# Layer norm statistics and first accumulations moved from VectorE to ScalarE in a fused decoder layer, with the order of the work redone

### What does this kernel compute?

```python
x = x + mamba(layernorm(x))                       # selective scan
x = x + cross_attention(ctx, layernorm(x), mask)  # 8 heads
x = x + moe(layernorm(x))                         # shared expert + top 1 of 8 routed experts

def layernorm(x, eps=1e-5):
    return (x - mean(x)) / sqrt(var(x) + eps)

# mamba: dt, B, C come from x_conv = silu(conv(x @ W_in)); 512 channels, 16 states
h   = exp(dt_t * A) * h + (dt_t * x_t) * B_t
y_t = sum over the 16 states of (h * C_t)

# routing: one expert for each token
top_id  = argmax(x @ gate_w);  score = sigmoid(max(x @ gate_w))
routed  = expert[top_id](x * score)               # silu(g) * u @ down, 512 wide
```

### Which lines change?

The mean and the variance of the second and third layer norm are made by ScalarE passes that sum (steps `m2`, `v2`, `m3`, `v3`) instead of by `bn_stats` and `bn_aggr` on VectorE. The first of the 16 accumulations of each block (a product with `C`, no addition) is made by ScalarE. The attention mask row is made by GpSimd. The routing of a group uses eight operations with a scalar for each partition instead of three wide ones. The weights of the experts are issued by SyncE at another slot. All slot tables are new.

```diff
 SP_SLOT
-  ("xs", 0): 3, ("base", 0): 4, ("oh", 0): 54
+  ("base", 0): 14, ("xs", 0): 35, ("oh", 0): 77
...
+            loads_at = UNITS + min(SP_SLOT[step] for step in (("xs", 0), ("base", 0), ("oh", 0)))
             for slot in range(FIRST_SLOT, LAST_SLOT):
-                if slot == UNITS + ACC_LAG:
+                if slot == loads_at:
                     sp.wait_ge(S["acc_done"], UNITS)
                     wait_full(sp, "o", 1, GROUPS - 2)
                     for dst, src in last_loads:
                         sp.dma_start(dst, src).then_inc(S["last_loaded"], 16)
...
+                elif name in ("m1", "m2", "m3"):        # ScalarE
+                    which = int(name[1])
...
+                    src, unused = norm_buffers(which, part)
+                    nc.scalar.activation(unused, src, ACT.Copy, accum_out=m.small[f"sum{which}"][:, part:part + 1]
+                                         ).then_inc(S[f"sum{which}"], 1)
+                elif name in ("v1", "v2", "v3"):
+                    which = int(name[1])
                     if part == 0:
+                        act.wait_ge(S[f"neg_mean{which}"], g + 1)
+                    src, unused = norm_buffers(which, part)
+                    nc.scalar.activation(unused, src, ACT.Square, bias=m.small[f"neg_mean{which}"][:, part:part + 1],
+                                         accum_out=m.small[f"ssq{which}"][:, part:part + 1]).then_inc(S[f"ssq{which}"], 1)
...
+                i = slot - ACC_LAG                      # ScalarE
+                if 0 <= i < UNITS and i % SLOTS < KI:
+                    g, b = i // SLOTS, i % KI
+                    act.wait_ge(S["hT_ready"], i + 1)
+                    wait_read(act, "ct", 0, g)
+                    wait_full(act, "y", KI - 1, g - 1)
+                    nc.scalar.activation(m.acc[:, b, :], m.hT[i % HT_BANKS][:], ACT.Copy, scale=m.c_tok[g % 2][:, b, 0:1]
+                                         ).then_inc(S["acc_done"], 1)
...
-                for b in range(GB):                     # VectorE
-                    nc.vector.bn_stats(st[:, 6 * b:6 * b + 6], src[:, b, :]).then_inc(S[f"bn{which}"], 1)
-                for b in range(GB):
-                    dve.wait_ge(S[f"bn{which}"], GB * g + b + 1)
-                    nc.vector.bn_aggr(mv[:, 2 * b:2 * b + 2], st[:, 6 * b:6 * b + 6]).then_inc(S[f"mv{which}_ready"], 1)
...
-                    nc.vector.tensor_tensor(v3("eq"), lg, row("mx"), ALU.is_equal).then_inc(bank_free("lg", 0, g), 1)
+                    for b in range(GB):
+                        ins = stt(v3("eq")[:, b, :], lg[:, b, :], m.small["mx"][:, b:b + 1], m.first[:], ALU.is_equal, ALU.mult)
+                    ins.then_inc(bank_free("lg", 0, g), 1)
...
-                    nc.vector.tensor_tensor(v3("eq"), v3("eq"), first, ALU.mult).then_inc(S["route"], 1)
...
-                    nc.vector.tensor_tensor(v3("oh"), first, row("m8"), ALU.is_equal).then_inc(S["onehot"], 1)
+                    for b in range(GB):
+                        ins = ts(v3("oh")[:, b, :], m.first[:], m.small["m8"][:, b:b + 1], None, ALU.is_equal)
+                    ins.then_inc(S["onehot"], 1)
...
-                    if n == 0:
-                        wait_read(dve, "ct", 0, g)
-                        wait_full(dve, "y", KI - 1, g - 1)
-                        ts(m.acc[:, b, :], m.hT[i % HT_BANKS][:], cn, None, ALU.mult).then_inc(S["acc_done"], 1)
...
+                elif name == "mb":                      # GpSimd, was on VectorE
+                    pool.wait_ge(S["mask_in"], 16 * (g + 1))
+                    ts(m.mask_neg[:], m.mask_all[:], 0.0, MASKED, ALU.is_equal, ALU.mult).then_inc(S["mask_neg"], 1)
```

More of the change, by code:

```diff
@@ L65 @@
 HT_LAG = 5
-PE_SLOT = {("z0", 0): -21, ("z", 0): -21, ("z0", 1): -13, ("z", 1): -13, ("y", 0): 0, ("y", 1): 0, ("y", 2): 0,
[13 rows of a table removed]
-ACT_SLOT = {("m1.0", 0): -16, ("m1.1", 0): -15, ("z", 0): -13, ("m1.2", 0): -10, ("m1", 0): -9, ("v1.0", 0): -7,
[18 rows of a table removed]
-DVE_SLOT = {("z", 0): -13, ("z", 1): -5, ("y", 0): 6, ("y", 1): 6, ("y", 2): 7, ("z", 2): 8, ("y", 3): 9,
[6 rows of a table removed]
-POOL_SLOT = {("nm1", 0): -6, ("ln1", 0): 7, ("yz", 0): 10, ("yz", 1): 10, ("yz", 2): 11, ("yz", 3): 12,
[5 rows of a table removed]
-SP_SLOT = {("xin", 0): -91, ("bb", 0): -76, ("bb", 1): -74, ("bb", 2): -72, ("bb", 3): -65, ("bb", 4): -58,
[3 rows of a table removed]
+PE_SLOT = {("z0", 0): -21, ("z", 0): -21, ("z0", 1): -12, ("z", 1): -11, ("y", 0): 0, ("y", 1): 0, ("y", 2): 0,
[13 rows of a table added]
+ACT_SLOT = {("m1.0", 0): -14, ("z", 0): -12, ("m1.1", 0): -12, ("m1.2", 0): -11, ("m1", 0): -10, ("z", 1): -3,
[21 rows of a table added]
+DVE_SLOT = {("z", 0): -11, ("z", 1): -3, ("y", 0): 6, ("y", 2): 7, ("y", 1): 7, ("y", 3): 9, ("z", 2): 9,
[5 rows of a table added]
+POOL_SLOT = {("nm1", 0): -3, ("yz", 0): 9, ("ln1", 0): 11, ("yz", 1): 11, ("yz", 2): 11, ("yz", 3): 12,
[5 rows of a table added]
+SP_SLOT = {("xin", 0): -75, ("bb", 0): -65, ("bb", 1): -54, ("bb", 2): -52, ("bb", 3): -51, ("xres", 0): -39,
[3 rows of a table added]
 SHIFT = {name: 1 for name in ("xin", "ln1", "n1", "t1", "xb", "xb0", "m1", "v1", "nm1", "cv", "th", "xc", "xd", "xd0", "ct", "B", "dt", "dx")}
@@ L134, in program @@
     return steps
-ACT_PARTS = {"m1": 4, "v1": 4, "n1": 4, "n2": 4, "n3": 4, "xb": 4, "th": 2, "dt": 2, "s": 2, "nm": 2}
+ACT_PARTS = {"m1": 4, "v1": 4, "m2": 4, "v2": 4, "m3": 4, "v3": 4, "n1": 4, "n2": 4, "n3": 4, "xb": 4, "th": 2, "dt": 2, "s": 2, "nm": 2}
 HALVES = ("z", "k", "v", "o", "q", "s", "xo", "lg", "g", "u", "dn", "xb", "xd")
@@ L228, in phase_a_memory @@
     m.small = {}
-    for name, w in (("st", 24), ("mv2", 8), ("mv3", 8), ("rs1", 4), ("rs2", 4),
-                    ("rs3", 4), ("nb1", 4), ("nb2", 4), ("nb3", 4), ("nmax", 32), ("sum", 32), ("rec", 32), ("sum1", 4), ("ssq1", 4), ("neg_mean", 4), ("mx", 4), ("eq", 32), ("m8", 4), ("oh", 32),
-                    ("top", 4), ("score", 4)):
+    for name, w in (("rs1", 4), ("rs2", 4),
+                    ("rs3", 4), ("nb1", 4), ("nb2", 4), ("nb3", 4), ("nmax", 32), ("sum", 32), ("rec", 32), ("sum1", 4), ("sum2", 4), ("sum3", 4), ("ssq1", 4), ("ssq2", 4), ("ssq3", 4), ("neg_mean1", 4), ("neg_mean2", 4), ("neg_mean3", 4), ("mx", 4), ("eq", 32), ("m8", 4), ("oh", 32),
+                    ("top", 4)):
         m.small[name] = sb("s_" + name, [P, w])
@@ L391, in step @@
                                  ).then_inc(S["base_stored"], 16)
+            loads_at = UNITS + min(SP_SLOT[step] for step in (("xs", 0), ("base", 0), ("oh", 0)))
+            assert SP_SLOT["xres", 0] < loads_at - UNITS
             for slot in range(FIRST_SLOT, LAST_SLOT):
-                if slot == UNITS + ACC_LAG:
+                if slot == loads_at:
                     sp.wait_ge(S["acc_done"], UNITS)
@@ L532, in scores @@
                 if not second:
+                    pe.wait_ge(S["mask_neg"], g + 1)
                     for j in range(HC):
@@ L572, in copy, with norm_buffers @@
                 return nc.scalar.activation(out, in_, ACT.Copy)
+            def norm_buffers(which, part):
+                unused = m.cv.rearrange("p a (b c) -> p (a b) c", c=D) if which == 1 else m.xn[:]
+                return (m.xin if which == 1 else m.x1)[:, part, :], unused[:, part, :]
             def step(name, k, g):
@@ L633, in step @@
                         ins.then_inc(S["normed"], 1)
-                elif name == "m1":
+                elif name in ("m1", "m2", "m3"):
+                    which = int(name[1])
                     if part == 0:
[L636 to L640, removed]
+                        if which == 1:
+                            act.wait_ge(S["x_in"], 16 * (g + 1))
+                            wait_count(act, "xc2_ready", KI * g)
+                        elif which == 2:
+                            wait_count(act, "xs_stored", 16 * g)
+                            wait_read(act, "o", 0, g)
+                            wait_read(act, "o", 1, g)
+                        else:
+                            wait_read(act, "xo", 0, g)
+                            wait_read(act, "xo", 1, g)
+                            wait_full(act, "t2", 1, g)
+                    src, unused = norm_buffers(which, part)
[3 more added lines that the diff above has]
+                    which = int(name[1])
                     if part == 0:
-                        act.wait_ge(S["neg_mean"], g + 1)
-                    nc.scalar.activation(m.cv.rearrange("p a (b c) -> p (a b) c", c=D)[:, part, :], m.xin[:, part, :], ACT.Square, bias=m.small["neg_mean"][:, part:part + 1],
-                                         accum_out=m.small["ssq1"][:, part:part + 1]).then_inc(S["ssq1"], 1)
+                        act.wait_ge(S[f"neg_mean{which}"], g + 1)
+                    src, unused = norm_buffers(which, part)
+                    nc.scalar.activation(unused, src, ACT.Square, bias=m.small[f"neg_mean{which}"][:, part:part + 1],
```

(103 more changed lines are left out.)

### What did one profiled run look like?

One profiled execution on the slowest core, in us unless ns is written; L12 is line 12 of the kernel. 1 busy time (PEld: TensorE's weight loads), 2 busy tenths in 40 slices (PEclk: granted clock), 3 DMA queues, 4 the chain that ended last, 5 costly groups with the idle time before them and its releaser, 6 DMA issues. The chain is left out here.

```text
span 1735.7 us, 23416 instructions
## 1 busy us (share of the span) xinstructions
PE 1347.7 (78%) x6718; PEld 898.6 (52%) x6718; DVE 1234.5 (71%) x1695; ACT 911.9 (53%) x2119; POOL 1077.2 (62%) x924
## 2 busy tenths in 40 slices
PE   2366796897889799888968987986795723999996
PEld 1143464565556456555645664664563413555554
DVE  0399999899999999999998999999951113222222
ACT  3566469538846973794597369537615200222221
POOL 2789888678787877878787778676620001343442
PEclk9667698998999799989989998998896765999998
DMA  4112110220202121011212010221110081122222
GB/s 145 43 37 80 43 31 32 68 61 31 69 19 73 38 65 59 31 55 39 67 43 63 31 55 19 69 65 34 44 37 1 0 277 47 32 42 43 43 43 30
DMA packets 66347, 91.42 MB, mean 53 GB/s; under 512 B 10256, under 2 KB 37904, under 8 KB 66224
## 3 DMA queue, kind: packets, MB, share of 16 engines
q1 hardware_dynamic: 58736, 79.70, 14.4%
q0 software_dynamic: 7488, 10.23, 3.7%
HBM read 75.75 MB, written 14.16 MB: 52 GB/s over the span
## 5 line engine op out<-in xcount | busy, mean ns | idle before, releaser
L913 POOL TENSOR_TENSOR shared<-shared 128x512 f32<-128x512 f32 x512 | 643.6, 1272 | 190.4 <-DVE shared L812 111.6
L812 DVE TENSOR_TENSOR_SCAN shared<-bank,shared 128x512 f32<-128x512 f32 x512 | 622.5, 1216 | 29.7 <-ACT bank L701 27.1
L701 ACT ACTIVATE bank<-shared,a_neg 128x508 f32<-128x508 f32 x512 | 353.2, 695 | 268.3 <-DVE shared L812 267.4
L563 PE MATMUL bank<-ident,shared 128*128 128x128 f32 x2048 | 347.2, 305 | 121.9 <-DVE acc L825 99.9
L563 PEld LDWEIGHTS bank<-ident,shared 128*128 128x128 f32 x2048 | 269.0, 157 | 269.5 <-DVE shared L812 154.4
L825 DVE SCALAR_TENSOR_TENSOR acc<-bank,c_tok,acc 128x512 f32<-128x512 f32 x480 | 351.3, 732 | 14.7 <-PE bank L563 14.4
L1117 POOL DMA_INDIRECT out<-e_y,slot x39 | 61.8, 1586 | 140.4 <-DVE e_y L1230 137.5
L1192 ACT ACTIVATE e_xT<-e_bank 128x256 f32<-128x256 f32 x39 | 15.0, 384 | 201.4 <-PE e_bank L1131 201.4
L887 POOL TENSOR_TENSOR shared<-shared 128x508 f32<-128x508 f32 (+2 forms) x96 | 109.4, 1139 | 14.6 <-ACT shared L674 10.1
L1220 DVE SCALAR_TENSOR_TENSOR e_act<-e_th,e_bank 128x512 f32<-128x512 f32 x39 | 26.8, 688 | 108.2 <-ACT e_th L1203 108.2
L622 ACT ACTIVATE sc<-bank,s_nmax 128x128 f32<-128x128 f32 x256 | 91.6, 379 | 17.0 <-DVE s_nmax L764 15.9
(11 more groups left out here) (176 smaller groups left out, 2288.7 us busy)
## 6 DMA issues: line engine op xcount, KB each, us to landing
shared<-b_rows SPq DMA_DIRECT2D x128, 256.0 KB, 3.2
ctx_at<-in_ctxT SPq DMA_DIRECT2D x8, 1024.0 KB, 7.0
shared<-in_x SPq DMA_DIRECT2D x8, 512.0 KB, 3.8
x<-in_x SPq DMA_DIRECT2D x8, 512.0 KB, 3.9
xs<-xn SPq DMA_DIRECT2D x8, 512.0 KB, 3.1
out<-x SPq DMA_DIRECT2D x8, 512.0 KB, 3.3
shared<-in_rt_gate SPq DMA_DIRECT2D x1, 4096.0 KB, 15.7
shared<-in_rt_up SPq DMA_DIRECT2D x1, 4096.0 KB, 26.1
```

What stands on the lines that cost most here:

```text
L563: ins = nc.tensor.transpose(m.hT[i % HT_BANKS][:, c * P:(c + 1) * P], m.h[:, n % H_RING, c, b * P:(b + 1) * P], m.ident[:])
L701: nc.scalar.activation(m.dA[i % DA_RING].rearrange("p (b t) -> p b t", b=GB)[:, :, 1:P], m.dt[g % 2][:, c, :].rearrange("p (b t) -> p b t" ...
L812: nc.vector.tensor_tensor_scan(m.h[:, n % H_RING, c, :], m.dA[i % DA_RING], m.u[:, i % U_RING, :], 0.0, ALU.mult, ALU.add).then_inc(S["h_r ...
L913: tt(m.u[:, i % U_RING, :], m.dtx[g % 2][:, c, :], m.bb[:, n % B_RING, :], ALU.mult).then_inc(S["u_ready"], 1)
```

### How fast was the old version?

| what | before |
|---|---|
| median time | 1736.03 us |
| time of the profiled execution / its span | 1737.43 us / 1735.7 us |
| busy in the span: TensorE, VectorE, ScalarE, GpSimd | 1347.7, 1234.5, 911.9, 1077.2 us |
| busy 60 to 1290 us: aggregation of the norm statistics, mask on VectorE | 5.1 us, 4.1 us |
| a group's routing on VectorE: `s_eq` from logits, times `first`, `s_oh` | 0.19, 2.77, 0.85 us |
| ScalarE, one square of 128x256 with a sum / reading the sum | 0.498 us / 0.189 us |
| last accumulations done / last store of the first phase issued | about 1278 us / 1399.1 us |

### What happened to the run time?

Faster: a run takes 4.8% less time than it did.

The changed kernel takes 1651.72 us (median of 4 runs, 1648.16 to 1652.53) against 1735.84 us beside it: 0.9517 of the time before, 95% interval 0.9493 to 0.9541, so 84 us are gone.

A forecast was written before the change was run, and what follows sets the result against it. The prediction took VectorE to bound the kernel until about 1278 us. Its terms: 1736 - 46 (units) - 36 (early loads) + 6 (last group's norms) = 1660 us, 8 in 10 between 1638 and 1690.

The forecast's parts named there:

- VectorE gains 46 us net over the units: Over the units: 76 us freed on VectorE less about 30 us taken back, nearly 6 us a stage.
- the early loads: At the end: expert weights issued about 100 us earlier, some 3 us for last stores stay, so 36 us go.
- the last group's longer norm chain: Last group: two norms become a longer chain over ScalarE and GpSimd, about 3 us each, plus 6 us.
- VectorE bounds the units: Until about 1278 us VectorE bounds; busy 143.5 of 155 us a full stage, nearly all the rest steps between instructions.
- 76 us freed: On VectorE: 69 us of busy time and about 7 us of steps between 120 fewer instructions.
- the term for routing: Routing on VectorE: eight small operations replacing three wide ones cost about 1.2 us a group, against 3.8.
- 30 us given back as waits: Some 80 us of new ScalarE work in bursts makes scans wait, TensorE has less slack: about 30 us back.
- My strongest way to the other side: ScalarE's stream stalls exponentials at bank handovers, 14 us a stage beyond VectorE's gain: 1750 us; slower by over 0.5%: 0.02.

### Why was the prediction right, and where its steps were not?

The forecast was 1660 us (1638 to 1690), the time 1651.72 us. Its parts were: VectorE gains 46 us net over the units, the early loads 36 us, the last group's longer norm chain costs 6 us. The early loads were understood. That the units came out near their 46 us is in part luck: two terms were wrong by about as much each, and the new order, on which the whole gain of the moved work hangs, had no term.

**The loads: right, 36 us forecast, 34.4 us measured.** I expected the experts' weights to be issued about 100 us earlier. Issued 107 us ahead of the last store, the weights leave 5.1 us between that store and routing instead of 39.5 us. With nothing but the loads moved, the kernel before took 1702.66 us instead of 1737.5 us beside it.

**VectorE bounds the units: right in kind, not the account of its idle time.** I read the gap between 143.5 us busy and 155 us as steps from one instruction to the next. It was waiting: over the stretch of units the kernel before is idle 86.0 us on VectorE, and the waits listed for it add to about 87 us (scans for exponentials 27.1 us, additions to `x` for TensorE 14.5 and for a DMA 11.5, accumulations 14.4, reciprocals 12.6, smaller ones). Back-to-back instructions overlap by some 0.09 us in the rows (in the changed kernel a scan of 1.21 us starts at 1204.60 us, the accumulation behind it at 1205.73 us). Over the units the durations of VectorE's instructions add up to 64.9 us less than before (counts times means), its busy time, in which an overlap counts once, to 49.5 us less. So 113 fewer instructions did not bring 7 us on top of their durations but 15 us less than them.

**76 us freed: mis-sized, 49.5 us.** (The operations I had listed as freed add up to 70.4 us, not to the 69 us that I wrote, so the term should have been 77 us.) Besides that overlap, the term for routing missed. I took eight small operations as 1.2 us a group against 3.8; they measured 2.8 us (15.1 and 4.4 us for seven groups). The price goes with what runs beside them. VectorE and GpSimd of the changed kernel at one such point, then of the kernel before at the product `s_eq` times `first`:

```profile
640.56 2.50 POOL L903 TENSOR_TENSOR shared<-shared 128x512 f32<-128x512 f32 x2
640.68 0.19 DVE L793 TENSOR_REDUCE s_m<-s_eq 128x4 f32<-128x32 f32 x1
640.90 2.45 DVE L796 TENSOR_SCALAR s_oh<-first,s_m 128x8 f32<-128x8 f32 x4
```

```profile
1129.93 4.53 POOL L861 TENSOR_TENSOR ctx_at<-ctx_at,mask_all 128x2048 f32<-128x2048 f32 x1
...
1131.30 3.20 DVE L784 TENSOR_TENSOR s_eq<-s_eq,first 128x32 f32<-128x32 f32 x1
```

Four operations on 8 elements take 2.45 us and end 0.3 us after GpSimd's products; at 1223.54 us in the same kernel four take 0.63 us. In the kernel before, the product took 3.20 us beside a GpSimd operation that ended with it, and 0.19 us in the last two groups. The four operations that read the logits from PSUM stay at 0.22 us each. The Trainium skill, "SBUF — State Buffer", section "Who interferes with whom", says that VectorE's `tensor_scalar` in a two-port mode and GpSimd block each other fully, and that a VectorE operation with two SBUF inputs contends with GpSimd's reads. These rows agree; in which mode `tensor_scalar` ran they do not show. The new order alone, with the wide form kept, had brought that product from 19.4 to 6.1 us and `s_oh` from 6.0 to 1.3 us. There the wide form cost 8.7 us in all, the small operations of the changed kernel 19.5 us, so the rewriting of the routing shows no gain of its own; it was not run alone.

**30 us given back as waits: not there.** I expected some 80 us of new work on ScalarE, in bursts that make scans wait. ScalarE's busy time over the units rose by 62.6 us (782.2 to 844.8), and VectorE's idle time went from 86.0 to 83.8 us. The errors of the two terms nearly cancelled: 76 - 30 = 46 us forecast, 51.8 us measured.

**The new order: a step that was missing.** I gave the slot tables no term; they decide whether the moved work pays. With early loads in all four, the kernel took 1702.66 us with the old tables (those of the kernel before) and the work on VectorE, 1682.03 us with the new tables alone, 1738.22 us with the work moved under the old tables, and 1651.72 us with both. In the old tables the moved work frees 39.4 us of VectorE and adds 73.5 us of idle time. My strongest way to the other side, ScalarE's in-order stream stalling the exponentials, is in kind what happened there: the scans' wait for exponentials rose from 26.5 to 53.2 us and the accumulations' wait for TensorE from 15.0 to 37.8 us. The place I had named for it, the handover of the banks, was not it, as the next point shows.

**Which piece paid.** I had counted the statistics as 24.8 us and the first accumulations as 23.3 us, much alike. Put back alone in the changed kernel, the accumulations cost 16 us (1667.57 us), the statistics about 5 us (1656.94 us, which is not clear of noise: the ratios to the kernel before are 0.9553 and 0.9517, and their 95% intervals overlap). Put back alone under the old tables, the statistics save 46 us (1738.22 to 1692.26 us) and the accumulations, with the statistics still on ScalarE, nothing (1742.03 us). The sums sit in ScalarE's stream behind VectorE's addition to `x`: 57.9 us of waits over 14 norms, 20.6 us in the new order. That this placing alone is the cause does not hold: moved to later slots in the old tables, the norm steps made it 1795.49 us. So it is shown that the statistics are the piece which the old order can't carry; by which wait they cost so much there stays open.

**The last group's norm chain, +6 us: too much.** The stretch grew by 0.3 us. With the statistics back on VectorE it took 121.3 us and not 123.6 us, so the longer chain costs 2.3 us.

The main cause of the measured 84 us (85.9 us between the two profiled spans): 34.4 us from the early loads, shown by that line alone to be worth 35 us, and 51.8 us over the units, of which the order gives 21 us by itself and the moved work 31 us more. In the old order the same work costs 34 us; without the statistics it gains 10 us there too (1692.26 us against 1702.66 us). The other stretches change by less than 1 us each.

The Trainium skill, "Perfetto Trace Analysis", section "Optimizing Scalar/DVE Operations", says that offloading some work to ScalarE may make sense when VectorE is saturated. Over the units this case agrees for the new order (31 us less) and not for the old one (34 us more), with the same work moved.

### What carries over to other kernels?

Where engines run in order with few buffers between them, count the time freed on the busiest engine as an upper bound. Here moving the work freed 34 to 39 us of VectorE in either order, and what was left of it, 31 us gained or 34 us lost, hung on the order of all the streams. Test such a change in both orders, and count the order as a term of its own. And look at what stands in a DMA queue behind a store that it doesn't need: here one line was worth 35 us.

### What did the runs show of the hardware?

- The size of a wait did not tell its cost. ScalarE waited 44.5 us for the banks of `y` in the changed kernel; with the accumulations behind those waits put back on VectorE the units took 18.9 us longer, as much as VectorE's busy time grew (19.7 us), so the waits had cost nothing. Its 57.9 us at the sums in the old order went with 58 us of new idle time on VectorE.
- TensorE's busy time is not fixed by the work: for the same matmuls it was 961.6 us in the changed kernel (granted clock 0.91) and 1030.1 us (0.86) with the work moved under the old tables and the norm steps later, where it waited more. After a wait of 3.60 us the eight matmuls of one projection took 6.15 us there, at a granted clock of 0.60; with the norm steps at their earlier slots they took 3.60 us, at 1.00.
- A ScalarE pass of 128x256 with a sum is two instructions, 0.40 to 0.50 us and 0.19 us for reading the sum, which overlap by about 0.1 us.
